# FP4 coding with full-width reciprocals and scales written by ScalarE, dense 16-bit products on VectorE, and another order of the pieces

## The edit

ScalarE writes the reciprocals of a piece to full width into `halves16` (`spread_inverse`) and the scales to full width into `codes` (`spread_scale`). VectorE multiplies two dense 16-bit tensors in `quant_halves` and in `quant_scaled`, which is on VectorE for all pieces; the two small instructions for `scl` and `inv` are gone. Maxima and powers have two buffers. The order of the calls differs in every engine's `quarter`.

```diff
+    def spread_inverse(act, q, u):
+        slot = u % RING
+        act.wait_ge(sem(quant_step[slot]), quant_steps(q, u) + 4)
+        nc.scalar.activation(by_block(halves16[slot]).bitcast(BF16), view(amax, slot * NBLK, [1, NBLK], [0, 32]), ACT.Copy,
+                             scale=4.0 / CODE_ONE).then_inc(inverse_spread, 1)
+
+    def quant_halves(dve, q, u):
+        slot = u % RING
+        one = Steps(dve, quant_step[slot], quant_steps(q, u) + 4)
+        dve.wait_ge(inverse_spread, q * QP + (u + 1))
+        one.did(nc.vector.tensor_tensor(halves16[slot][:], codes[slot][:], halves16[slot][:].bitcast(BF16), ALU.mult))
+
+    def spread_scale(act, q, u):
+        slot = u % RING
+        act.wait_ge(sem(quant_step[slot]), quant_steps(q, u) + 5)
+        nc.scalar.activation(by_block(codes[slot]), view(pow2, slot * NBLK, [1, NBLK], [0, 32]), ACT.Copy,
+                             scale=0.25 * CODE_ONE).then_inc(scale_spread, 1)
...
-        one.did(nc.vector.tensor_scalar(scl[:, u % RING, :], pow2[:], 0.25 * CODE_ONE, None, ALU.mult))
...
-        one.did(nc.vector.tensor_scalar(inv[:], pow2[:], 4.0 / CODE_ONE, None, ALU.mult))
...
     def quant_scaled(eng, engine, q, u):
...
         eng.wait_ge(rounded, q * QP + (u + 1))
-        engine.tensor_tensor(blocks, y, view(scl, u % RING * NBLK, [1, NBLK], [0, 32]), ALU.mult
-                             ).then_inc(coded_first if u == 0 else coded, 1)
+        eng.wait_ge(scale_spread, q * QP + (u + 1))
+        engine.tensor_tensor(codes[u % RING][:], halves16[u % RING][:], codes[u % RING][:], ALU.mult).then_inc(coded, 1)
...
             taps(0)
+            piece(2)
+            piece(3)
             taps(1)
...
             taps(2)
-            piece(2)
-            piece(3)
             taps(3)
...
             ln_spread(pe, n)
-            ln_mean(pe, n + 1)
             turn_back(pe, q, 0)
             turn_piece(pe, q, 2)
+            ln_mean(pe, n + 1)
             channel_means(q, 0)
             turn_max(q, 0)
+            turn_back(pe, q, 1)
             ln_var(pe, n + 1)
             ln_spread(pe, n + 1)
-            turn_back(pe, q, 1)
             turn_piece(pe, q, 3)
...
-            plane_tiles(q, 1, 1)
-            plane_halo(q, 0)
+            plane_tiles(q, 1, 1, 0)
             turn_back(pe, q, 2)
             if not last:
                 turn_piece(pe, q + 1, 0)
-            plane_tiles(q, 1, 0)
+            turn_back(pe, q, 3)
+            plane_halo(q, 0)
             plane_halo(q, 1)
             if last:
                 ln_var(pe, nb(0))
-            turn_back(pe, q, 3)
...
-            quant_scaled(pool_eng, nc.gpsimd, q, 1)
...
             image_gate(q, 1)
+            spread_scale(act, q, 2)
+            spread_inverse(act, q, 3)
+            ln_square(act, n + 2)
+            spread_scale(act, q, 3)
+            if not last:
+                keep_turned(act, q + 1, 0)
+            keep_weights(act, q, 2)
+            keep_weights(act, q, 3)
+            if not last:
+                spread_inverse(act, q + 1, 0)
             plane_act(q, 0)
             if not last:
-                keep_turned(act, q + 1, 0)
-            ln_square(act, n + 2)
+                spread_scale(act, q + 1, 0)
             plane_act(q, 1)
...
             ln_rstd(dve, q * 2)
-            quant_codes(dve, q, 0)
             norm_end(q, 0)
             channel_max(q, 0)
             norm_start(q, 1)
-            quant_scaled(dve, nc.vector, q, 0)
             quant_largest(dve, q, 1)
-            quant_scales(dve, q, 1)
+            quant_largest(dve, q, 2)
+            quant_halves(dve, q, 1)
             quant_codes(dve, q, 1)
+            quant_scaled(dve, nc.vector, q, 1)
             channel_stats(q, 0)
             ln_rstd(dve, q * 2 + 1)
-            quant_largest(dve, q, 2)
             norm_end(q, 1)
...
-            first()
             if last:
+                first()
...
             else:
                 quant_largest(dve, q + 1, 0)
-                quant_scales(dve, q + 1, 0)
+                quant_halves(dve, q + 1, 0)
+                first()
+                quant_codes(dve, q + 1, 0)
                 second()
+                quant_scaled(dve, nc.vector, q + 1, 0)
                 third()
```

More of the change, by code:

```diff
@@ L111, in metaformer_kernel @@
     gtmp = small("gtmp", [P, 3], F32)
[L112 to L115, removed]
+    amax = small("amax", [P, RING, NBLK], F32)
+    pow2 = small("pow2", [P, RING, NBLK], F32)
     std = small("std", [TT, NT], F32)
@@ L547, in metaformer_kernel @@
     raw_loaded = [sem(f"raw_loaded{i}") for i in range(RING)]
-    turned, turned_kept, coded_first, coded, back_turned, weights_kept = (
-        sem("turned"), sem("turned_kept"), sem("coded_first"), sem("coded"), sem("back_turned"), sem("weights_kept"))
+    turned, turned_kept, coded, back_turned, weights_kept = (
+        sem("turned"), sem("turned_kept"), sem("coded"), sem("back_turned"), sem("weights_kept"))
     def load_up(sync, start, slot):
@@ L575, in turn_back @@
         i = q * QP + u
[L576 to L579, removed]
+        pe.wait_ge(coded, i + 1)
         pe.wait_ge(weights_kept, i + 1)
@@ L597, in keep_weights @@
                              ).then_inc(weights_kept, 1)
-    QSTEPS = 8
-    def quant_largest(dve, q, u):
[L603 to L613, removed]
+    QSTEPS = 6
@@ new lines, in metaformer_kernel, with quant_steps, by_block @@
+    quant_step = ["quant_step0", "quant_step1"]
+    inverse_spread, scale_spread = sem("inverse_spread"), sem("scale_spread")
+    def quant_steps(q, u):
+        return q * (QP // RING * QSTEPS) + u // RING * QSTEPS
+    def by_block(t):
+        return t[:].rearrange("p (a b) -> p a b", b=32)
+    def quant_largest(dve, q, u):
+        slot = u % RING
+        one = Steps(dve, quant_step[slot], quant_steps(q, u))
+        dve.wait_ge(turned_kept, q * QP + (u + 1 + RING))
+        one.did(nc.vector.tensor_reduce(amax[:, slot, :], by_block(codes[slot]), AX.X, ALU.max, apply_absolute_value=True))
@@ L614, in quant_scales @@
         one.wait()
-        one.did(nc.vector.tensor_scalar(amax[:], amax[:], 1e-30 / CODE_ONE, None, ALU.max))
+        one.did(nc.vector.tensor_scalar(amax[:, slot, :], amax[:, slot, :], 1e-30 / CODE_ONE, None, ALU.max))
         one.wait()
-        one.did(nc.vector.tensor_scalar(pow2[:].bitcast(U32), amax[:].bitcast(U32), 0x7F800000, None, ALU.bitwise_and))
+        one.did(nc.vector.tensor_scalar(pow2[:, slot, :].bitcast(U32), amax[:, slot, :].bitcast(U32), 0x7F800000, None,
+                                        ALU.bitwise_and))
@@ L619, in quant_scales @@
         one.wait()
-        one.did(nc.vector.tensor_scalar(scl[:, u % RING, :], pow2[:], 0.25 * CODE_ONE, None, ALU.mult))
-        one.wait()
-        one.did(nc.vector.reciprocal(pow2[:], pow2[:]))
-        one.wait()
-        one.did(nc.vector.tensor_scalar(inv[:], pow2[:], 4.0 / CODE_ONE, None, ALU.mult))
-        one.wait()
-        one.did(nc.vector.tensor_tensor(halves16[u % RING][:].rearrange("p (a b) -> p a b", b=32), blocks,
-                                        view(inv, 0, [1, NBLK], [0, 32]), ALU.mult))
+        one.did(nc.vector.reciprocal(amax[:, slot, :], pow2[:, slot, :]))
@@ L629, in quant_codes @@
+    def spread_scale(act, q, u):
+        slot = u % RING
+        act.wait_ge(sem(quant_step[slot]), quant_steps(q, u) + 5)
+        nc.scalar.activation(by_block(codes[slot]), view(pow2, slot * NBLK, [1, NBLK], [0, 32]), ACT.Copy,
+                             scale=0.25 * CODE_ONE).then_inc(scale_spread, 1)
     def quant_codes(dve, q, u):
         i = q * QP + u
-        one = Steps(dve, "quant_step", i * QSTEPS + 7)
+        one = Steps(dve, quant_step[u % RING], quant_steps(q, u) + 5)
         y = halves16[u % RING]
@@ L643, in quant_scaled @@
     def quant_scaled(eng, engine, q, u):
-        blocks, y = [t[u % RING][:].rearrange("p (a b) -> p a b", b=32) for t in (codes, halves16)]
         eng.wait_ge(rounded, q * QP + (u + 1))
-        engine.tensor_tensor(blocks, y, view(scl, u % RING * NBLK, [1, NBLK], [0, 32]), ALU.mult
-                             ).then_inc(coded_first if u == 0 else coded, 1)
+        eng.wait_ge(scale_spread, q * QP + (u + 1))
+        engine.tensor_tensor(codes[u % RING][:], halves16[u % RING][:], codes[u % RING][:], ALU.mult).then_inc(coded, 1)
     half_added, rounded = sem("half_added"), sem("rounded")
@@ L913, in quarter @@
                 total(q + 1)
[L914 to L917, removed]
+            ln_sqtotal(pool_eng, n + 2)
             pool_eng.wait_ge(hw_gate, n + 2)
@@ L924, in quarter @@
             if not last:
-                quant_scaled(pool_eng, nc.gpsimd, q, 3)
-                ln_sqtotal(pool_eng, n + 2)
                 second_total(q + 1)
@@ L962, in quarter @@
             ln_std(act, n, 1)
-            ln_square(act, n + 1)
             keep_weights(act, q, 0)
             keep_turned(act, q, 2)
+            ln_square(act, n + 1)
```

(21 more changed lines are left out.)

## The computation

```python
def quantize_to_mxfp4(w, block_size=BLOCK_SIZE):
    K, N = w.shape
    wb = w.reshape(K // block_size, block_size, N)
    amax = jnp.max(jnp.abs(wb), axis=1, keepdims=True)
    exp = jnp.floor(jnp.log2(jnp.maximum(amax, 1e-30))) - 2.0
    scales = jnp.exp2(exp)
    x = wb / scales
    idx = jnp.digitize(jnp.abs(x), FP4_MIDS)
    q = jnp.sign(x) * FP4_GRID[idx]
    return (q, scales)
...
# x + gated convolution of the normed x; then t + FFN(norm(t)) with w = q * scales
gate = (g_hw[:, None, :, :] + g_ch[:, :, :, None] + g_cw[:, :, None, :]) * (1.0 / 3.0)
return x * gate
```

## Baseline

| what | before |
|---|---|
| median of three runs | 1741.02 us |
| profiled execution: its own time, its span | 1738.89 us, 1737.0 us |
| busy over the span: PE, DVE, ACT, POOL | 1594.7, 1213.6, 465.7, 302.8 us |
| granted TensorE clock, 182 to 258 us | 0.66 of full speed |
| gate stage, L620 `scl` (DVE, 128x32), x16 | 8.9 us, mean 554 ns |
| gate stage, L624 `inv` (DVE, 128x32), x16 | 4.5 us, mean 280 ns |
| gate stage, L637 clamp (DVE, 128x1024 f16), x16 | 8.1 us, mean 506 ns |
| gate stage, L647 `quant_scaled` on DVE, x4 | 4.9 us, mean 1218 ns |
| gate stage, L647 `quant_scaled` on POOL, x12 | 22.8 us, mean 1900 ns |

### Profiler output for the unedited kernel

One profiled execution on the slowest core, in us unless ns is written; L12 is line 12 of the kernel. 1 busy time (PEld: TensorE's weight loads), 2 busy tenths in 40 slices (PEclk: granted clock), 3 DMA queues, 4 the chain that ended last, 5 costly groups with the idle time before them and its releaser, 6 DMA issues.

```text
span 1737.0 us, 25180 instructions
## 1 busy us (share of the span) xinstructions
PE 1594.7 (92%) x9050; PEld 1526.3 (88%) x9050; DVE 1213.6 (70%) x1753; ACT 465.7 (27%) x712; POOL 302.8 (17%) x183
## 2 busy tenths in 40 slices
PE   3957758899999999899879999999999999999997
PEld 3755647799999999899869999999999999999997
DVE  6989898588777787699879998544544465554454
ACT  2233122333333334255443434111111111111110
POOL 4545344212222222100022212000000000000000
PEclk9957575899999999899989999999999999999998
DMA  7443230000000000010001000120100014444216
GB/s 176 107 94 113 56 105 23 23 1 1 0 0 0 0 0 25 1 54 20 0 0 38 20 36 20 46 77 24 47 25 24 24 61 62 61 43 67 98 17 58
DMA packets 110791, 71.60 MB, mean 41 GB/s; under 512 B 74212, under 2 KB 102806, under 8 KB 110486
## 3 DMA queue, kind: packets, MB, share of 16 engines
q1 hardware_dynamic: 105943, 70.87, 18.1%
q10 hardware_dynamic: 4800, 0.09, 0.2%
HBM read 56.70 MB, written 16.19 MB: 42 GB/s over the span
## 4 chain that ended last, share of the span: by engine, by line
PE 83%; DVE 10%; issue 3%; ACT 1%; POOL 1%; DMA 0%; SPq 0%; ACTq 0%; DVEq 0%; POOLq 0%
PE bank L1566 42%; PE bank L1203 9%; PE bank L1213 9%; PE bank L1384 7%; PE bank L1657 4%; PE bank L806 3%; PE bank L769 2%; PE bank L278 1%; PE bank L790 1%; PE bank L312 1%; DVE S L346 1%; DVE SQ L338 1%; DVE XN L324 1%; DVE gate L1014 1%; DVE HL L1276 1%
## 5 line engine op out<-in xcount | busy, mean ns | idle before, releaser
L1566 PE MATMUL bank<-xhi,kwh 128*128 (+1 forms) x1024 | 350.0, 342 | 0.3 <-DVEq L2021 0.3
L1566 PE MATMUL bank<-xlo,kwh 128*128 (+1 forms) x1024 | 349.3, 341 | 0.0
L1566 PE MATMUL bank<-xhi,kwl 128*128 (+1 forms) x1024 | 349.0, 341 | 0.0
L1964 DVE TENSOR_TENSOR prod<-sgk,bank 128x392 f32<-128x392 f32 x128 | 71.9, 562 | 271.6 <-ACT sgk L1947 271.6
L1947 ACT ACTIVATE sgk<-bank 128x392 f32<-128x392 f32 x128 | 63.7, 498 | 530.8 <-PE bank L1921 274.6
L1566 PEld LDWEIGHTS bank<-xhi,kwh 128*128 128x128 f32 x1024 | 192.6, 188 | 0.7 <-issue 0.7
L1566 PEld LDWEIGHTS bank<-xlo,kwh 128*128 128x128 f32 x1024 | 192.4, 188 | 0.0
L1566 PEld LDWEIGHTS bank<-xhi,kwl 128*128 128x128 f32 x1024 | 192.2, 188 | 0.0
L1213 PE MATMUL bank<-HH,wq 128*128 128x392 f32 x512 | 183.5, 358 | 0.6 <-DVE HL L1276 0.6
L1203 PE MATMUL bank<-XH,wq 128*128 128x392 f32 x512 | 173.0, 346 | 3.9 <-DVE XH L1024 3.9
L1203 PE MATMUL bank<-XL,wq 128*128 128x392 f32 x512 | 172.6, 345 | 0.9 <-DVE XL L1026 0.8
(11 more groups left out here) (217 smaller groups left out, 3224.8 us busy)
## 6 DMA issues: line engine op xcount, KB each, us to landing
cwraw<-in_L_conv_conv_w SPq DMA_DIRECT2D x16, 576.0 KB, 3.9
kraw<-in_L_ffn_w_gate SPq DMA_DIRECT2D x16, 512.0 KB, 3.6
kraw<-in_L_ffn_w_up SPq DMA_DIRECT2D x16, 512.0 KB, 4.6
y_d<-XC SPq DMA_DIRECT2D x8, 784.0 KB, 3.9
fin<-y_d SPq DMA_DIRECT2D x8, 784.0 KB, 9.4
out<-fin SPq DMA_DIRECT2D x32, 196.0 KB, 8.2
X<-in_x SPq DMA_DIRECT2D x12, 392.0 KB, 6.4
raw<-in_L_ffn_up_kernel SPq DMA_DIRECT2D x8, 512.0 KB, 5.6
```

Source lines behind the costliest of these rows:

```text
L1566: mm = nc.tensor.matmul(dst, w(t), v(t), start=t == 0 and k == 0, stop=t == n - 1 and k == 2)
L1964: nc.vector.tensor_tensor(prod[:, f, :], sgk[:, f, :], banks[2 + f][:, 0:TC], ALU.mult).then_inc(k_prod, 1)
```

## Measured

Change in run time: +0.71%.

The changed kernel takes 1752.47 us (median of four runs, 1750.06 to 1752.79) against 1740.26 us before (four runs, 1737.65 to 1741.09). The ratio is 1.0071, with a 95% interval of 1.0058 to 1.0083: slower by 12.2 us. The profiled execution took 1752.79 us, with a span of 1751.0 us.

What follows compares the result with a forecast made beforehand. The prediction took the gate stage to be bound by the order of work across engines, not VectorE's load. Later gates cost 15 us, 5 came back, so 10 us more: 1751 us, range 1729 to 1763.

Steps and rivals of the forecast that it cites:

- VectorE is the fullest engine, but the order decides: Gate stage: VectorE is busy 68.84 us of a 76 us quarter, yet the order of work sets when `second` starts.
- 4 were foreseen: VectorE in a quarter: dropping `scl`, `inv` and part of `halves`, less three scalings taken back, leaves about 4 us less work.
- The rival: VectorE's load is the true bound: 4 us saved in each of four quarters, plane gate hidden, 1725 us; faster overall 0.30.
- A dense 16-bit product takes about 0.7 us: VectorE's coding: estimated 0.7 us, between the 1.23 us of `halves` and the 0.5 us of the clamp.
- `second` about 4 us later in each of three quarters: End of a quarter: late plane gate and GpSimd's sums put `second` near 247 us, not 243.33; scaling before `third` adds 0.7.
- Three microseconds in the last quarter: End of the last quarter: the new order costs 3 us there, against about 4 us in the other three.
- Coding the first piece ahead of the loop gives back 2 us: Start of the gate stage: coding the first piece before the loop was to save 2 us.
- Less traffic from GpSimd gives back 3 us: Gate stage: less traffic from GpSimd was to save some 3 us.
- 15 - 5 = 10 us: Whole kernel: 15 us lost to the new order, less 5 us given back, so 10 us more.
- the prediction's 1 us a batch: TensorE, end of a quarter: each of three transpose batches ahead of the first halo product takes about 1 us.

## Afterwards

### Why the prediction came out right, and which of its steps did not

The prediction said 1751 us, 10 us slower, from TensorE's and ScalarE's new order at the end of a quarter. Measured were 1752.47 us against 1740.26, ratio 1.0071 (1.0058 to 1.0083). The cause was right; that the number came so close is luck, as the terms behind it were off by up to 6 us each, with both signs.

**The main cause is the order of the work at the end of a quarter.** All 28 tiles of the second plane stand there ahead of the transposes of the next quarter's first piece; ScalarE does the first plane gate only behind that piece's spread, and on VectorE `first`, the first instruction of the gate, stands behind the piece's maxima and product and waits for the plane gate. With that order put back on TensorE and ScalarE, and the new coding kept, the kernel took 1735.98 us: 16.5 us less than the changed kernel, and 0.9976 (0.9965 to 0.9986) of the kernel before. TensorE's part is the larger: the first halo product and the next piece's transposes ahead of the last 14 tiles gave 1743.48 us, 1.0007 (0.9997 to 1.0016). ScalarE's part alone gave 1753.13 us, no gain in the median: its gate came 3 us earlier, but VectorE still waited for the piece. With TensorE's order back as well, the rest (ScalarE's order, and the third batch of transposes behind both halo products) brought 5 us more, from 1.3 us above the kernel before to 3.8 below it; so the two parts do not add. And the new order in the kernel before, with the old coding, gave 1748.65 us, 1.0045 (1.0028 to 1.0062).

| | old order of the end | new order of the end |
|---|---|---|
| old coding | 1739.8 to 1740.3 us | 1748.65 us |
| new coding | 1735.98 us | 1752.47 us |

The corners were run beside kernels of before of 1739.8 and 1740.26 us. The new coding gains 3.8 us with the old order and seems to lose as much with the new one, where the two intervals overlap by a little, so that this second half is not firm; the gate stages of the profiled executions point the same way (319.1 and 315.6 us with the old order, 330.1 and 332.0 with the new one). The two columns are not a clean pair: GpSimd's order and the early loads of pieces 2 and 3 are new in all but the upper left corner, and VectorE's order goes with the coding. What these do by themselves was not tested.

Point by point:

- *VectorE is the fullest engine, but the order decides.* So it was. VectorE's busy time in the third quarter fell from 68.84 to 63.13 us, 5.7 where 4 were foreseen, while the quarter grew from 76.0 to 79.6. The rival, that VectorE's load is the true bound and would come through whole as 16 us, falls: with the old order back, VectorE was busy for 62.1 us of that quarter and the gain was 3.8 us net. (Its price, 1725 us, lay below the prediction's own range, which began at 1729.)
- *A dense 16-bit product takes about 0.7 us.* Undisturbed, the trace has 0.69 us (median of `halves` and of the scaling alike) against 1.23 for the product by blocks; the means, with waits, are 0.79 and 0.93. The Trainium skill, page "VectorE: DVE Perf Modes", section "What auto-detection actually checks", says that a product of two tensors reaches double rate if all are 16-bit with unit step. The two durations agree with that: the reciprocals and scales that were repeated along a block had a step of zero.
- *`second` about 4 us later in each of three quarters.* This step was too small: 6.0 us in the mean, 17.9 in all. In the third quarter the first plane gate was foreseen 41.9 us behind the second half of the norm (`norm_end`) and `second` 46.4, just behind GpSimd's two gate sums. The gate was done at 250.15 us, 40.6 us behind it, 1.3 sooner than foreseen, mostly because the three batches of transposes ahead of the halo product, put at about 1 us each, took 0.45. The sums were done at 254.98, 45.5 behind. But `second` waited 3.3 us more for the three code instructions that the change puts between `first` and `second`. They took 4.9 us for 1.3, each held until a GpSimd instruction ended. The Trainium skill, page "SBUF — State Buffer", section "Terms", says that VectorE and GpSimd share a port pair which one of them locks for a whole instruction. The trace agrees: the three end 0.28, 0.29 and 0.28 us behind GpSimd's. With the codes moved behind `second` the time stayed at 1753.21 us, because `second` then took 5.04 us instead of 3.41 beside GpSimd's next sum. So moving these three instructions did not remove this wait.
- *Three microseconds in the last quarter.* It was 0.4 us. In the kernel before, the chain of that quarter runs not through the first plane gate, which the new order delays, but through the second (313.57 us) and the standard deviation behind it on ScalarE. And the first 28 plane tiles took 8.89 us after, at a granted clock of 0.90, and 10.13 before, at 0.79; in other quarters of both kernels they took 8.8 to 10.4 us, so these 1.2 us are not put down to the change.
- *Coding the first piece ahead of the loop gives back 2 us.* This step failed. It cost 3.35 us: the first `norm_end` started at 31.92 us instead of 28.57. ScalarE did both spreads and the copy of piece 1, with a table load before it and one behind, ahead of the standard deviation, which ended at 29.6 instead of 25.1 us. With the deviation ahead of the spreads it ended at 25.2 us and the first `norm_end` moved to 30.16, held by the codes on VectorE; the total did not change (1753.15 us), so how much of the 3.35 reaches the end is open.
- *Less traffic from GpSimd gives back 3 us.* It was 5.1 us from `second` to the next quarter's norm (14.8 to 13.1 us, three times), but less traffic is not shown to be the reason: with all of GpSimd's scalings kept and only the order changed, the same stretch fell to 12.6 us. What the traces have in common is that GpSimd's sums no longer run beside `third`, whose first instruction took 4.94 us before and 3.41 after. Another 3.6 us between the two norm halves (four times 0.9) was not foreseen. There the chain ran through the scaling of piece 0 on VectorE, its transposes and the channel means; with piece 0 scaled in the quarter before, it runs through the coding of piece 1.

The sum was 15 - 5 = 10 us; the trace has 17.9 + 3.35 + 0.4 - 5.1 - 3.6 = 12.9 us in the gate stage. The errors had both signs and nearly cancelled.

### What to carry to other kernels

When a change moves work off the fullest engine and reorders the queues of the others, price the order first: follow what now stands ahead of the instruction that releases the fullest engine, on every engine in turn. Test coding and order apart, in both combinations; here the coding was a gain of 3.8 us with the old order at the end of a quarter, which the new order hid. And before two engines that hinder each other are moved against each other, ask what takes the place of the instruction that was moved.

### What the runs showed of the hardware

- A VectorE instruction of 0.43 us took 1.84 and 1.94 us beside GpSimd's sums, and a two-operand f32 instruction of 3.41 us took 5.04. GpSimd's two gate sums took 4.71 us beside VectorE's and 3.19 us beside its reduction and small instructions (both orders put back).
- ScalarE writes 32 values to 1,024 columns, each repeated 32 times, in 1.05 us, about what a plain copy of 1,024 columns takes (1.02 us).
- Eight transposes right behind the plane tiles took 0.45 us at a granted clock of 1.00 (2.4 GHz), and 1.03 us at 0.50 (1.2 GHz) where TensorE had waited before them; the prediction's 1 us a batch was the price of the waiting case.
